# Expert rows weighted and added in DRAM by indirect transfers, the last expert's combined by a one-hot matrix, keys spread by ScalarE

### Which function is being tuned?

```python
ln2 = _layernorm(hidden_after_attn, ln2_weight, ln2_bias).reshape(-1, H_)
probs = softmax(ln2 @ router_weight.T)                # 16 experts
top_p, top_i = top_k(probs, 2)
cap = ceil(T * 2 / 16 * 1.25)                         # 160 slots an expert
pos = (cumsum(onehot, axis=0) * onehot).sum(-1) - 1   # rank of a row within its expert
keep = pos < cap
buf = zeros((16, cap + 1, 512)).at[exp_idx, pos_c].add(ln2[tok] * keep)
h1 = gelu(einsum('ech,efh->ecf', buf, moe_w1))        # 512 -> 1024
h2 = einsum('ecf,ehf->ech', h1, moe_w2)               # 1024 -> 512
out_ent = h2[exp_idx, pos_c] * (gate * keep)
moe_out = zeros((T, 512)).at[tok].add(out_ent)
x = x + (hidden_after_attn + moe_out)
```

### Which lines change?

Five things.

- The rows scattered into `dispatched` carry four more numbers each: row number plus 1, the two gates, the first expert. They are read back as `meta`, and VectorE makes from them, for every slot, its row (`tokens`) and its gate (`gates`).
- ScalarE scales an expert's rows by the gate as it evicts them, and GpSimd adds them to `acc` in DRAM by two indirect transfers an expert with `compute_op=ALU.add`, for experts 0 to 14. `acc` begins with `x_all`; empty slots add to spare rows behind it. At the end `acc` is loaded back to `x_all`.
- The last expert's rows stay in SBUF, split in high and low parts, and TensorE multiplies them by one-hot matrices; VectorE adds the result.
- GpSimd's and part of the key spreading goes to ScalarE.
- The two normalizations in a row become one: the second standard deviation is worked out from the first variance.

The core of the diff:

```diff
@@ sync
-            sp.dma_start(dispatched.rearrange("(a p) d -> p a d", p=P),
+            sp.dma_start(dispatched.rearrange("(a p) d -> p a d", p=P)[:, :, 0:D],
                          zeros.unsqueeze(1).broadcast_to([P, SLOTS // P, D])).then_inc(s["kv_moved"], 16)
+            sp.dma_start(dispatched.rearrange("(a p) d -> p a d", p=P)[:, :, D:DW],
+                         zeros[:, 0:DW - D].unsqueeze(1).broadcast_to([P, SLOTS // P, DW - D])).then_inc(s["kv_moved"], 16)
...
+            sp.wait_ge(s["e_acc"], NT)
+            sp.dma_start(acc[0:ROWS, :].rearrange("(r p) d -> p r d", p=P), x_all[:, :, :]).then_inc(s["acc_in"], 16)
             sp.wait_ge(s["scattered"], 16 * NT * TOPK)
...
             load_rows(1, 1)
-            def store_rows(e, q, done): ...
+            by_expert = dispatched.rearrange("(e c) d -> c e d", c=CAP)[:, :, D:DW]
+            sp.dma_start(meta[0], by_expert[0:P]).then_inc(s["meta_in"], 16)
+            for j in range(P // REM):
+                sp.dma_start(meta[1][j * REM:j * REM + REM], by_expert[P:CAP]).then_inc(s["meta_in"], 16)
...
+            sp.wait_ge(s["rows_out0"], 32 * (E // 2))
+            sp.wait_ge(s["rows_out1"], 32 * (E // 2 - 1))
+            for r in range(NT):
+                sp.dma_start(x_all[:, r, :], acc[r * P:r * P + P, :]).then_inc(s[f"acc_back{r // 4}"], 16)
@@ tensor
+            combine(0, 0), combine(0, 1), combine(0, 2)
+            for r in range(NT):
+                combine(1, r)
+                r + 3 < NT and combine(0, r + 3)
@@ tensor, combine(part, r)
+                hot = hot_last[part][:, r * P:r * P + P]
+                nc.tensor.matmul(out, hot, last_hi[part][:, :], start=(part == 0), stop=False)
+                last = nc.tensor.matmul(out, hot, last_lo[part][:, :], start=False, stop=(part == 1))
@@ scalar
-            b1(n), c1(n - 1), b2(n), b2v(n), b3(n), c2(n - 1, psA0), b5(n), c1(n), c2(n, psA1, last=True)
+            def spread_head(kv, part, g, lo, hi):
+                dst = (keyB, valB)[part].rearrange("p b (g s) -> p b g s", g=KVH)[:, :, g, lo:hi]
+                return nc.scalar.activation(dst, kv[:, part, :, :].rearrange("p s b -> p b s"), ACT.Copy, scale=headmask[:, g:g + 1])
+            b1(n), c1(n - 1)
+            act.wait_ge(s["b_v"], NT)
+            act.wait_ge(s["a_o"], NT)
+            act.wait_ge(s["kv_moved"], 64 + 16 * (NT - 2) + 32)
+            spread_loaded(0, 0), spread_loaded(0, 1), b2(n), b2v(n), spread_loaded(0, 2), b3(n)
+            spread_loaded(0, 3), spread_loaded(1, 0), spread_loaded(1, 1), c2(n - 1, psA0)
+            spread_loaded(1, 2), spread_loaded(1, 3), b5(n)
+            act.wait_ge(s["c_kve"], n)
+            for part in range(2):
+                for g in range(HG):
+                    last = spread_head(kv_tile[0], part, g, NB * (n - 1), NB * n)
+            last.then_inc(s["d_keys"], 1)
+            c1(n), c2(n, psA1, last=True)
@@ scalar, expert(i, q)
+                wait(act, "m_gate", e + 1)
                 wait(act, "m_rem", e + 1)
                 wait(act, f"rows_out{q}", i * 32)
-                copy(rows_out[q][0:REM, 1, :], bank[6 + q][0:REM, :], "m_part")
+                nc.scalar.activation(rows_out[q][0:REM, 1, :], bank[6 + q][0:REM, :], ACT.Copy,
+                                     scale=gate_now[q][0:REM, 1:2]).then_inc(s["m_part"], 1)
@@ gpsimd
...
-            spread_keys(nc.gpsimd, kv_all, 0, NB * (n - 1))
-            rsqrt("c", n), rsqrt("d", n)
-            spread_keys(nc.gpsimd, kv_tile[0], NB * (n - 1), NB * n).then_inc(s["d_keys"], 1)
+            rsqrt_both(n)
...
+            for e in range(E - 1):
+                q = e % 2
+                if e:
+                    pool.wait_ge(s[f"rows_out{1 - q}"], 32 * ((e + 1) // 2))
+                pool.wait_ge(s["m_t2e"], e + 1)
                 pool.indirect_dma_start(
+                    out=acc, out_offset=bass.IndirectOffsetOnAxis(ap=tokens[1][0:REM, e:e + 1], axis=0),
+                    in_=rows_out[q][0:REM, 1, :], in_offset=None, compute_op=ALU.add,
+                ).then_inc(s[f"rows_out{q}"], 16)
+                pool.wait_ge(s["m_main"], e + 1)
+                pool.indirect_dma_start(
+                    out=acc, out_offset=bass.IndirectOffsetOnAxis(ap=tokens[0][:, e:e + 1], axis=0),
+                    in_=rows_out[q][:, 0, :], in_offset=None, compute_op=ALU.add,
+                ).then_inc(s[f"rows_out{q}"], 16)
@@ vector, c_norm(n)
-                norm("c", z3, tile_of(x_all, n), n)
+                v.tensor_scalar(ve2[:, 0:1], mv[:, 1:2], EPS, None, ALU.add)
+                v.tensor_scalar(ve2[:, 1:2], mv[:, 1:2], 1.0 + EPS, EPS * EPS, ALU.mult, ALU.add).then_inc(s["ln_c_ve"], 1)
...
-                norm("d", z4, z3, n)
+                wait(dve, "ln_c_rs", n + 1)
+                v.tensor_scalar(z4, tile_of(x_all, n), mv[:, 0:1], rstd2[:, 1:2], ALU.subtract, ALU.mult).then_inc(s["ln_d_z"], 1)
@@ vector, experts
+            split(0, 0), inputs(1, 1), slot_tables(), gate_of(0, 0), outputs(0, 0)
+            split(0, 1), inputs(2, 0), gate_of(1, 1), outputs(0, 1)
@@ vector, slot_tables
+                dve.wait_ge(s["meta_in"], 16 * (1 + P // REM))
```

More of the change, by code:

```diff
@@ L40 @@
 NO_SLOT = 4096
+DW = D + 4
 FK = FFN // P
@@ L53 @@
 C_CAUSAL, C_ROPE, C_IOTA = 516, 532, 660
-C_END = C_IOTA + CAP
+C_TOK = C_IOTA + CAP
+C_DUMP, C_LAST = C_TOK + NT, C_TOK + NT + 2
+C_END = C_LAST + 2
 KW = P + HG
@@ L68, in sb, with over @@
             return tensor
-        def over(name, under, at, shape):
-            return nc.alloc_sbuf_tensor_at(name, [P, *shape], F32R, offset=place[under] + 4 * at)
+        def over(name, under, at, shape, dt=F32R):
+            return nc.alloc_sbuf_tensor_at(name, [P, *shape], dt, offset=place[under] + 4 * at)
         def sem(name):
             return ctx.enter_context(nc.semaphore(name))
-        dispatched = nc.dram_tensor("dispatched", [SLOTS, D], F32).ap()
-        expert_out = nc.dram_tensor("expert_out", [SLOTS + 1, D], F32).ap()
+        dispatched = nc.dram_tensor("dispatched", [SLOTS, DW], F32).ap()
+        acc = nc.dram_tensor("acc", [ROWS + CAP, D], F32).ap()
+        last_dram = nc.dram_tensor("last_dram", [1, ROWS], F32).ap()
         kv_dram = nc.dram_tensor("kv_dram", [NT - 2, P, 2, NB * B], F32).ap()
@@ L134, in build @@
         WprojLo = over("WprojLo", "late", 4096, [REP, D])
+        hot_last = [over(f"hot_last{i}", "late", 4096 + i * ROWS, [ROWS]) for i in range(2)]
+        last_slots = wloop[:, 4096:4096 + ROWS]
         bufT = [scratch[:, 640 * q:640 * q + 640].rearrange("p (k c) -> p k c", k=DK) for q in range(2)]
@@ L155, in build @@
         UTlo = over("UTlo", "qbuf", 2560, [D])
-        z5 = qbuf[:, :].rearrange("p (r d) -> p r d", r=NT)
-        gathered_last = z5
+        z5w = qbuf[:, :].rearrange("p (r d) -> p r d", r=NT)
+        z5 = z5w[:, :, 0:D]
+        last_hi = [over(f"last_hi{i}", "qbuf", 2 * i * D, [D]) for i in range(2)]
+        last_lo = [over(f"last_lo{i}", "qbuf", (2 * i + 1) * D, [D]) for i in range(2)]
         h1lo = over("h1lo", "WoutHi_place", 0, [FK, P])
@@ L171, in build @@
         sb("opThi_place", [P, D])
-        z2, z3, z4, qfT, kv_stage, z4T = (stageB[:, i, :] for i in range(6))
+        z2, _, z4, qfT, kv_stage, z4T = (stageB[:, i, :] for i in range(6))
         opThi = over("opThi", "opThi_place", 0, [D])
@@ L190, in build @@
         iota = cst[:, C_IOTA:C_IOTA + CAP]
+        token1 = cst[:, C_TOK:C_TOK + NT]
+        dump = [cst[:, C_DUMP + i:C_DUMP + i + 1] for i in range(2)]
+        last_slot = [cst[:, C_LAST + i:C_LAST + i + 1] for i in range(2)]
         def small(name, n, dt=F32):
@@ L210, in build @@
         top8, idxf = table(3, 0, 64), table(3, 64, 16)
-        topp, pos, slot, keep, gate, t16, slotf, keep_last, keep_rest = (table(3, 256 + 16 * i, 16) for i in range(9))
-        gate16, gate_last = table(3, 416, 16), table(3, 432, 8)
+        topp, pos, slot, keep, t16, slotf, keep_last = (table(3, 256 + 16 * i, 16) for i in range(7))
+        last1 = table(3, 432, 8)
+        meta = [table(0, 64 * i, 64).rearrange("p (e c) -> p e c", e=E) for i in range(2)]
+        meta2 = table(0, 0, 128).rearrange("p (w e c) -> p w e c", w=2, e=E)
+        chosen = table(0, 128, 32).rearrange("p (w e) -> p w e", w=2)
+        spare = table(0, 160, 32).rearrange("p (w e) -> p w e", w=2)
+        gates = table(0, 192, 32).rearrange("p (w e) -> p e w", w=2)
+        gate_now = [table(0, 224 + 2 * q, 2) for q in range(2)]
         onehot, picked = table(4, 0, 256), table(4, 256, 256)
@@ L216, in build @@
         idx8 = sb("idx8", [P, 64], U32)
-        scat, gath, gath_last = sb("scat", [P, 16], U32), sb("gath", [P, 16], U32), sb("gath_last", [P, 8], U32)
+        scat = sb("scat", [P, 16], U32)
+        tokens = [over(f"tokens{i}", "stageB", 256 + 16 * i, [E], U32) for i in range(2)]
         bank = [ctx.enter_context(nc.psum_tensor(f"bank{i}", [P, 512], F32)) for i in range(8)]
@@ L230, in build @@
         s = Sems()
```

(152 more changed lines are left out.)

66 lines of the change are left out of this document (24 added, 42 removed).

### What did one profiled run look like?

The page is one execution under the profiler, slowest core; times in us unless marked ns, Lnnn a source line. Parts: engine busy times, 40 slices in busy tenths (PEclk is TensorE's granted clock), DMA queues, the critical chain, the costliest instruction groups (busy, mean ns, idle before and its releaser), DMA issues.

```text
span 766.0 us, 11875 instructions
## 1 busy us (share of the span) xinstructions
PE 666.1 (87%) x4271; PEld 530.0 (69%) x4271; DVE 461.6 (60%) x1033; ACT 277.8 (36%) x671; POOL 111.6 (15%) x119
## 2 busy tenths in 40 slices
PE   6978899999999999745858858899999999999940
PEld 3726677686877777534847657788888888888820
DVE  0058665655656464855577756666677776667745
ACT  0243332222232222110372324545666554566610
POOL 0011010110202010431203335000000000000173
PEclk9899999999999999967989959999999999999975
DMA  8959633333342602603000244887888788788278
GB/s 306 401 210 399 273 124 131 123 130 134 119 167 86 224 30 87 222 0 111 1 1 1 87 202 172 309 307 265 285 305 296 277 292 308 258 290 305 83 215 212
DMA packets 29819, 148.43 MB, mean 194 GB/s; under 512 B 3302, under 2 KB 7526, under 8 KB 23007
## 3 DMA queue, kind: packets, MB, share of 16 engines
q1 hardware_dynamic: 26590, 137.78, 49.0%
q0 software_dynamic: 3200, 10.28, 4.7%
HBM read 129.11 MB, written 19.14 MB: 194 GB/s over the span
## 4 chain that ended last, share of the span: by engine, by line
PE 48%; issue 19%; DVE 10%; POOL 6%; ACT 3%; DMA 1%; DVEq 0%; POOLq 0%; ACTq 0%
PE bank L728 17%; PE bank L748 4%; PE bank L741 4%; PE bank L749 4%; PE bank L750 4%; PE bank L402 3%; PE bank L556 2%; POOL stream L1028 2%; POOL rstd L962 2%; DVE stats L1047 2%; PE bank L685 2%; PE bank L762 1%; PE bank L627 1%; DMA qbuf<-expert_out,gath_last 1%; DVE scratch L1127 1%
## 5 line engine op out<-in xcount | busy, mean ns | idle before, releaser
L728 PE MATMUL bank<-scratch,stream 128*128 128x160 f32 x1024 | 142.0, 300 | 3.9 <-DVE scratch L1362 2.3
L728 PEld LDWEIGHTS bank<-scratch,stream 128*128 128x128 f32 x1024 | 140.7, 190 | 5.5 <-DVE scratch L1362 2.6
L1390 DVE TENSOR_TENSOR w2lo<-stream,w2hi 128x512 fp32r<-128x512 f32 x128 | 87.8, 686 | 53.4 <-ACT w2hi L931 53.4
L931 ACT ACTIVATE w2hi<-stream 128x512 fp32r<-128x512 f32 x128 | 77.1, 615 | 0.0
L962 POOL TENSOR_TENSOR rstd<-ve,mhalf 128x1 f32<-128x1 f32 x40 | 22.0, 549 | 311.4 <-DVE ve L1053 311.4
L775 ACT ACTIVATE late<-bank 32x512 f32<-32x512 f32 (+1 forms) x32 | 19.0, 592 | 109.2 <-PE bank L750 80.2
L1028 POOL DMA_INDIRECT stream<-expert_out,gath x16 | 16.4, 1025 | 254.8 <-DMA expert_out<-late 250.2
L748 PE MATMUL bank<-w2hi,h1hi 128*128 128x512 f32 x128 | 51.7, 404 | 0.0
L1392 DVE TENSOR_TENSOR h1lo<-scratch,h1hi 128x128 fp32r<-128x128 f32 x128 | 37.5, 293 | 22.9 <-ACT h1hi L939 22.8
L781 ACT ACTIVATE stageB<-bank,vec 128x128 f32<-128x128 f32 x64 | 24.1, 457 | 74.8 <-PE bank L402 74.8
L556 PE MATMUL bank<-stageB,wloop 128*128 128x128 f32 x384 | 49.5, 291 | 1.6 <-ACT stageB L781 1.6
(11 more groups left out here) (197 smaller groups left out, 1168.0 us busy)
## 6 DMA issues: line engine op xcount, KB each, us to landing
stream<-w SPq DMA_DIRECT2D x32, 2048.0 KB, 7.9
stream<-ctx_tr SPq DMA_DIRECT2D x8, 2048.0 KB, 7.8
stream<-ctx_nat SPq DMA_DIRECT2D x8, 2048.0 KB, 8.1
dispatched<-stageB SPq DMA_DIRECT2D x1, 5120.0 KB
expert_out<-late SPq DMA_DIRECT2D x16, 256.0 KB, 7.7
late<-dispatched SPq DMA_DIRECT2D x15, 256.0 KB
stream<-wqkv SPq DMA_DIRECT2D x1, 3072.0 KB, 23.4
stage<-phi SPq DMA_DIRECT2D x8, 256.0 KB, 7.2
```

The costliest lines, as they stand in the source:

```text
L728: last = nc.tensor.matmul(bank[2 + f % 2][:, 0:CAP], W1[q][:, k, f * P:(f + 1) * P], bufT[q][:, k, :], start=(k == 0), stop=(k == DK - 1))
L931: nc.scalar.activation(w2hi[:, f, :], W2[q][:, f, :], ACT.Copy).then_inc(s["m_w2hi"], 1)
L1390: v.tensor_tensor(w2lo[:, f, :], W2[q][:, f, :], w2hi[:, f, :].bitcast(F32), ALU.subtract).then_inc(s["m_w2lo"], 1)
```

### What were the times without the change?

| | |
|---|---|
| time, median of 3 (lowest, highest) | 766.84 us (765.95, 770.42) |
| the profiled execution: its own time | 767.92 us |
| its span, mean granted TensorE clock | 766.0 us, 0.945 |
| busy: TensorE, VectorE, ScalarE, GpSimd | 666.1, 461.6, 277.8, 111.6 us |

### Faster or slower?

Faster: a run takes 3.2% less time than it did.

| | before | after |
|---|---|---|
| time, median | 768.27 us of 4 (765.95 to 770.42) | 744.26 us of 4 (738.90 to 746.60) |
| ratio, 95% interval | | 0.9678 (0.961 to 0.9746) |
| profiled execution: time, span, mean granted clock | 767.92, 766.0, 0.945 | 746.49, 744.6, 0.956 |

The change saves 24 us. The forecast was 724 us, with a range from 714 to 742.

The account below looks back on a forecast made before the run. The prediction took TensorE to bound the kernel from 440 us until 719.5 us, with only moving after. It summed 766.8 - 35 (tail) - 10 (spreading) - 4 (normalization) + 6 (tables, zeroing) to about 724 us, between 714 and 742.

Parts of the forecast that it names:

- Then nothing is left but moving: End of the kernel before: after 719.5 us only stores, 24 gathers and adds remain, to 766.0; removing this tail saves 35 us.
- the new tail: Behind 719.5 us: eviction and split 1.3 us, matmuls about 6.2 more, last add and store 3 to 4; ends near 731.
- 35 less 6: 35 us saved at the end, against costs of 5 us stall for the slot tables and 1 us extra zeroing.
- Spreading on ScalarE: Key spreading leaves GpSimd, where it stretched two VectorE operations on the chain by 12.3 us; 10 us counted as saved.
- Merged normalization: One normalization instead of two in a row: about 2 us saved on the last tile and 2 us in the loop.
- a 5 us wait for the tables: Inside expert 0, VectorE and ScalarE wait in order for slot tables of some 4,000 16-byte packets: 5 us lost.
- The 1 us for the extra zeroing: Cost counted against the change for the additional zeroing: 1 us.
- The feared case: Adding transfers need more than an expert's 16.8 us, ScalarE waits for its row buffer; at 22 us a pair, about 802 us; slower 0.04.

### Why was the prediction wrong?

**The main cause of the measured outcome.** The time fell by 24 us, from 768.3 to 744.3, and somewhat more than half of that (13.2 us, measured alone) comes from where it was expected, the 24 gathers at the end. But that end gave only half of what was forecast, since those gathers ran beside TensorE's last expert. In the kernel before, GpSimd began to gather the rows of the first fifteen experts at 723.05 us, while TensorE worked on expert 15 until 736.3. Only what stood behind that could be saved: the stretch from expert 15's first matmul to the end fell from 46.5 to 28.3 us, by 18.2 us.

**The step that failed: TensorE computes "until its last second-layer matmul ends at 719.5 us", "Then nothing is left but moving".** The chain of waits had left TensorE at 719.57 us because the gathers waited for expert 14's store; that was read as TensorE's end. The prediction then laid the new tail behind 719.5 and counted 35 us. Expert 15 takes 16.8 us, and 35 less 16.8 is 18.2, the measured number. TensorE's busy time shows it without the timeline: 15.86 of the last 46 us, and on the page of the kernel before, nine tenths of the slice from 708.6 us and four tenths of the slice from 727.7 us. A kernel before without any gather, which leaves the mixture out of its output, took 748.96 us beside 770.17; if TensorE had ended at 719.5 it would have taken about 729. The expert part of the change alone (adding transfers, slot tables, one-hot combine) saved 13.2 us, where the prediction had 35 less 6.

**The new tail itself: its size right.** From the last expert's last matmul the prediction counted about 11.5 us. In the trace 11.5 us lie between the start of the combine (733.13) and the end (744.6): 6.9 us for its 32 matmuls, under which the eviction and split of the last rows ran, and 4.6 us for the last adds and the store.

**Spreading on ScalarE: mechanism right, 10 us forecast, 7.8 or 11.1 measured.** With the spreading back on GpSimd the kernel took 752.68 us, ratio 0.9779 against 0.9678, or 7.8 us more; with two normalizations in both kernels the same step was 745.81 to 756.95 us, or 11.1 us. In the traces the last tile takes 39.0 to 39.9 us from its start to the eviction that feeds its output projection where GpSimd spreads (four traces), and 28.9 to 30.5 us where ScalarE does (four traces). A spread of 768 elements took 1.62 us, not the 1 us assumed, while a plain activation of 1024 contiguous elements took 1.04. The eight fill ScalarE from 320.25 to 334.8, so that it, and no longer VectorE, sets the pace of the last tile. What stretched VectorE is seen in the kernel before, GpSimd's two spreads one behind the other:

```profile
318.27 14.92 POOL L280 TENSOR_TENSOR stream<-stream,cst 128x3072 f32<-128x3072 f32 x2 [4.88 <-PE bank L502]
```

The two VectorE operations beside them took 7.39 us from 318.94 and 6.83 us from 327.44, instead of 0.69 and 1.22. The second ended at 334.27, 1.08 us after GpSimd's pair (333.19): about its usual time, as if it had only then begun. This fits what the Trainium skill says in "SBUF - State Buffer", section "Who interferes with whom": GpSimd and VectorE share one port pair that one of them holds for a whole instruction.

**Merged normalization: 4 us forecast (2 at the last tile, 2 in the loop), none or 4.3 measured.** Its shortening of the last tile is in the traces: from the tile's end to the transposes 6.4 us before and 3.4 after, and 5.7 with two normalizations in the otherwise changed kernel. So the merge gives 2.3 us there, and 0.7 us belongs to GpSimd's spreading, which had stretched one operation of the second normalization to 1.28 us from 0.55. In the time it is not seen: that kernel took 745.81 us, ratio 0.9668 against 0.9678. By the attention's output projection the gain was lost again, 1.5 us of it in twelve matmuls that ran at a granted clock of 0.64 in the changed kernel's trace and of 1.00 in the other. With the spreading on GpSimd, the merge made 756.95 into 752.68, with intervals that overlap. The 2 us for the loop are neither shown nor excluded: the last tile started at 302.2 to 304.3 us in the four traces with the merge, at 303.7 to 305.1 in the four without.

**The clock: left out of the prediction.** The granted clock is 1.00 at 2.4 GHz and 0.50 at 1.2 GHz. Below are four stretches of the same matmuls, after and then before: start and end, length, busy us (instructions) of TensorE, of its weight loads, of VectorE, ScalarE and GpSimd, then the mean granted clock, the DMA share and the rate in GB/s. The kernel after, last tile's first projection, its output projection, the attention's output projection, and the one-hot matmuls:

```profile
309.60:317.00 7.40, 7.39 (x26) 5.87 (x27) 1.62 (x7) 0.00 (x0) 0.70 (x1) 0.77 0.89 291
336.00:341.60 5.60, 5.47 (x12) 3.80 (x12) 0.04 (x1) 1.83 (x6) 0.00 (x0) 0.52 0.51 152
392.60:397.30 4.70, 4.66 (x14) 3.79 (x15) 1.83 (x3) 0.00 (x0) 0.00 (x0) 0.64 0.02 3
444.60:456.50 11.90, 11.87 (x64) 11.62 (x64) 2.92 (x11) 0.00 (x0) 9.16 (x10) 0.75 0.51 196
```

The kernel before:

```profile
309.20:314.80 5.60, 5.55 (x24) 4.57 (x25) 3.16 (x10) 0.00 (x0) 1.10 (x2) 1.00 1.10 359
345.20:348.30 3.10, 3.01 (x12) 2.18 (x12) 0.01 (x1) 0.00 (x0) 0.00 (x0) 1.00 0.00 0
402.20:405.40 3.20, 3.19 (x14) 2.46 (x15) 1.88 (x2) 0.00 (x0) 0.00 (x0) 1.00 0.02 5
452.50:463.10 10.60, 10.54 (x64) 10.30 (x64) 3.00 (x11) 0.00 (x0) 8.16 (x9) 0.84 0.49 186
```

The same work took 7 us longer in the after profile (29.6 against 22.5), with a clock of 0.52 to 0.77 where it had been 1.00 in three of the four stretches and 0.84 in the last. The change is not shown to be the reason. In two of the stretches the kernel before varies as much by itself: without its gathers, and the same up to the experts, it took 4.64 us for the last tile's output projection (3.03 above, 5.48 in the kernel after) and 4.59 us for the first twelve matmuls of the attention's (3.13 and 4.57). In the other two it stays open. The last tile's first projection ran slow in two of the four traces with the spreading on ScalarE and in none of the four with it on GpSimd. The one-hot matmuls took 11.9 us in five of the six traces with the new expert part and 10.4 in the sixth, and 10.4 and 10.6 in the two with the old one. The changed kernel's own four runs lie 7.7 us apart (738.9 to 746.6), the fastest with a mean granted clock of 0.970, the profiled one with 0.956.

**Slot tables and the experts: a 5 us wait for the tables forecast, 3.4 us measured, of another kind.** The tables are loaded as some 4,000 packets of 16 bytes. These loads were requested from 467.4 us on, landed in 2.1 and 3.3 us each, and were there when VectorE came to them at 477.8; 1.7 us were lost at expert 1, to VectorE's table arithmetic standing in front of ScalarE's first scaled eviction. The other 1.7 us are 0.12 us an expert: a scaled eviction takes 0.69 us, a plain one 0.60. The Trainium skill, "ScalarE: Activation LUTs", section "What ACT_TABLE_LOAD costs", gives about 93 ns for each per-partition operand of an activation; the trace agrees, with 685 against 597 ns. With plain evictions an expert's period fell from 16.89 to 16.80 us, against 16.77 in the kernel before. The 1 us for the extra zeroing is not seen: the last tile's start moved by 0.35 us.

**The feared case, adding transfers slower than an expert: not so.** The thirty transfers landed in 7.4 us (median) of a period of 16.89, and a kernel without any of them had the same period.

### What carries over to other kernels?

The chain that ended last shows which work released which, not when an engine falls silent: before a tail is priced, read the timeline of the bounding engine up to the very end of the span, for work that runs beside the chain bounds what removing the chain can save. Adding rows in DRAM by indirect transfers cost this stage, which TensorE bounds, nothing, as each buffer had a period of 16.9 us in which its 7.4 us transfer could land. A small step taken from a stretch where TensorE often waits may not show in the time: here 2.3 us did not, in a kernel whose own runs lie 7.7 us apart.

### What did the runs show that was not expected?

- Sixteen-byte packets by the thousand were quick to land as loads, 2.1 us for 8 KB and 3.3 us for 32 KB (512 and 2,048 packets). The zeroing of the same columns, 40 KB in 2,560 packets beside the 5 MB one, took 30.1 us to land, and the instruction that issued the next transfer on that queue, of 256 KB, took 12.4 us; the last tile started only 0.35 us later for all this.
- ScalarE took 1.62 us for 768 elements read and written with a stride, and 1.04 us for 1024 in a row. Which of the two strides costs it was not tried.
- A 0.09 us longer eviction lengthened the next 64 matmuls by 0.09 us (8.70 to 8.79), though ScalarE idled four to five us before it.
